# A three-stage transformer tower on one core: the first 320 places of its event order taken from another table

### What is the reference?

```python
hashed = (input_ids + 1)[None] * primes[:, None, None] % NUM_BUCKETS
emb = ...                                # 8 tables x 24 channels
h = layernorm(emb) * ln_scale + ln_bias
# attention, 12 heads of 16 channels, on layernorm(h)
attn = softmax(q @ k.T * D ** -0.5)
out = (attn @ v) @ proj_w.T + proj_b
t = out / norm(out)                      # per head
sim = softmax(where(t @ t.T * 10 < 0, -inf, t @ t.T * 10))
out2 = (sim @ v) @ proj_w.T + proj_b
h = h + out2
# feed forward: top 2 of 8 experts for each token, gelu, weights w1, w2
h = h + moe(layernorm(h))
```

### What was edited?

The diff moves places in the table `PLACE` and nothing else: no instruction is added or removed, and from place 326 on both lists are the same. Of the table, a few lines:

```diff
     ('load_sim',): (
-        293, 308, 324, 329, 333, 336, 354, 365, 371, 374, 376, 410, 477, 480, 493, 496, 497, 502, 546, 549, 562, 566,
+        314, 320, 325, 329, 333, 336, 354, 365, 371, 374, 376, 410, 477, 480, 493, 496, 497, 502, 546, 549, 562, 566,
...
     ('save', 0): (
-        139, 185, 239, 304, 361, 439, 534, 614, 705, 782, 860, 915),
+        142, 191, 243, 298, 361, 439, 534, 614, 705, 782, 860, 915),
```

More of the change, by code:

```diff
@@ L154 @@
     ('embed_norm', 'stats'): (
-        0, 19, 64, 199),
+        0, 10, 60, 179),
     ('embed_norm', 'moments'): (
-        1, 22, 70, 200),
+        1, 16, 65, 207),
+    ('embed_norm', 'rstd'): (
+        2, 27, 72, 231),
+    ('embed_norm', 'centre'): (
+        3, 34, 82, 233),
     ('load_qk',): (
[2 rows of a table removed]
[2 rows of a table added]
         334, 351, 364, 369, 377, 378, 462, 474, 479, 500, 512, 514, 541, 542, 545, 547, 570, 576, 617, 619, 621, 625,
         641, 654),
[L163 to L166, removed]
     ('embed_norm', 'affine'): (
-        7, 35, 88, 242),
+        7, 37, 91, 245),
     ('attn_stats', 'stats'): (
-        8, 38, 105, 254),
+        8, 38, 96, 260),
     ('attn_stats', 'moments'): (
-        11, 39, 122, 270),
+        9, 41, 108, 266),
     ('attn_stats', 'rstd'): (
-        12, 43, 149, 325),
+        11, 44, 148, 272),
+    ('attn_norm',): (
+        13, 45, 175, 341),
     ('x_transpose',): (
-        20, 25, 56, 63, 201, 206, 350, 353),
-    ('attn_norm',): (
-        21, 44, 165, 341),
+        14, 18, 53, 64, 205, 212, 350, 353),
     ('q_proj',): (
-        30, 65, 219, 398),
+        24, 67, 218, 398),
+    ('mid', 'q_proj'): (
+        26, 74, 224, 420),
     ('k_proj',): (
-        32, 73, 224, 413),
-    ('mid', 'q_proj'): (
-        33, 71, 236, 420),
+        33, 71, 222, 413),
+    ('c_proj',): (
+        35, 80, 234, 424),
     ('mid', 'k_proj'): (
-        34, 75, 249, 422),
-    ('c_proj',): (
-        36, 80, 231, 424),
+        36, 78, 226, 422),
     ('v_proj',): (
-        40, 42, 83, 91, 243, 250, 509, 521),
+        39, 43, 84, 92, 242, 249, 509, 521),
     ('mid', 'c_proj'): (
-        41, 109, 255, 432),
+        40, 89, 241, 432),
     ('max_unit',): (
[5 rows of a table removed]
[5 rows of a table added]
         403, 408, 412, 415, 421, 425, 431, 434, 440, 444, 448, 453, 459, 464, 470, 473, 483, 487, 494, 506, 513, 517,
@@ L203 @@
     ('max_row',): (
-        67, 114, 160, 223, 264, 326, 389, 489, 557, 650, 734, 819),
+        70, 115, 164, 216, 268, 326, 389, 489, 557, 650, 734, 819),
     ('exp_unit',): (
[4 rows of a table removed]
[4 rows of a table added]
         399, 400, 401, 405, 409, 414, 423, 426, 430, 436, 442, 447, 449, 452, 457, 466, 469, 476, 482, 486, 495, 503,
@@ L219 @@
     ('save', 0): (
-        139, 185, 239, 304, 361, 439, 534, 614, 705, 782, 860, 915),
+        142, 191, 243, 298, 361, 439, 534, 614, 705, 782, 860, 915),
     ('normalise', 0): (
-        174, 196, 247, 311, 370, 446, 540, 631, 711, 803, 875, 917),
+        159, 198, 250, 312, 370, 446, 540, 631, 711, 803, 875, 917),
     ('o_transpose', 0): (
-        259, 263, 456, 458, 719, 726, 922, 924),
+        261, 264, 456, 458, 719, 726, 922, 924),
     ('proj_norm',): (
-        271, 276, 472, 485, 747, 750, 938, 946),
+        277, 281, 472, 485, 747, 750, 938, 946),
     ('unit_tokens', 'squares'): (
-        280, 488, 751, 945),
+        283, 488, 751, 945),
     ('unit_tokens', 'rstd'): (
-        290, 498, 761, 947),
+        294, 498, 761, 947),
+    ('unit_tokens', 'scale'): (
+        306, 531, 788, 951),
     ('load_sim',): (
[1 row of a table removed]
[1 row of a table added]
         581, 609, 612, 618, 624, 632, 672, 684, 694, 700, 723, 724, 727, 756, 776, 809, 821, 822, 825, 834, 845, 852,
@@ L235 @@
         1026, 1041, 1056, 1058, 1061, 1063, 1072),
-    ('unit_tokens', 'scale'): (
-        305, 531, 788, 951),
     ('t_transpose',): (
-        315, 323, 556, 560, 801, 802, 955, 958),
+        316, 324, 556, 560, 801, 802, 955, 958),
     ('mid', 't_transpose'): (
```

### What did one profiled run look like?

The page is one execution under the profiler, slowest core; times in us unless marked ns, Lnnn a source line. Parts: engine busy times, 40 slices in busy tenths (PEclk is TensorE's granted clock), DMA queues, the critical chain, the costliest instruction groups (busy, mean ns, idle before and its releaser), DMA issues.

```text
span 603.4 us, 11968 instructions
## 1 busy us (share of the span) xinstructions
PE 527.3 (87%) x3532; PEld 322.1 (53%) x3533; DVE 428.4 (71%) x927; ACT 336.7 (56%) x790; POOL 225.4 (37%) x282
## 2 busy tenths in 40 slices
PE   0558899995999999999997998779999999999991
PEld 0224223532335323444253333468998999999990
DVE  3579998794888999898669989966666444334420
ACT  1123676774788798788987877224423334423430
POOL 6892230423350234201411420031355666666542
PEclk9989999996999999999999999867999999999996
DMA  4282151129231348321314459387133333233321
GB/s 117 57 123 54 32 84 22 33 54 128 52 59 25 58 73 106 49 67 23 76 30 94 93 67 297 92 259 238 26 49 53 56 53 57 46 52 54 45 28 20
DMA packets 42252, 45.24 MB, mean 75 GB/s; under 512 B 10419, under 2 KB 37045, under 8 KB 42198
## 3 DMA queue, kind: packets, MB, share of 16 engines
q0 software_dynamic: 12864, 19.97, 19.5%
q1 hardware_dynamic: 29334, 24.62, 18.6%
HBM read 17.88 MB, written 7.70 MB: 42 GB/s over the span
## 4 chain that ended last, share of the span: by engine, by line
PE 61%; DVE 18%; issue 6%; POOL 5%; DMA 4%; ACT 3%; DVEq 1%; SPq 1%; POOLq 0%; ACTq 0%
PE psum L1400 11%; PE psum L1541 10%; PE psum L1518 8%; DVE MX L1187 6%; PE psum L1461 5%; PE psum L1468 5%; PE psum L1453 5%; PE psum L1525 4%; PE psum L1490 4%; DVE arena L1201 3%; POOL H L668 3%; PE psum L1425 2%; PE psum L1437 2%; DMA result<-T,slot_dest 2%; ACT arena L828 2%
## 5 line engine op out<-in xcount | busy, mean ns | idle before, releaser
L828 ACT ACTIVATE arena<-psum 128x512 f32<-128x512 f32 x384 | 205.4, 615 | 50.4 <-PE psum L1461 28.1
L1187 DVE TENSOR_REDUCE MX<-psum 128x1 f32<-128x512 f32 x192 | 123.0, 679 | 20.9 <-PE psum L1453 20.3
L1201 DVE SCALAR_TENSOR_TENSOR arena<-arena 128x1024 f32<-128x1024 f32 x96 | 116.9, 1238 | 10.3 <-ACT arena L828 10.1
L1400 PE MATMUL psum<-arena 128*17 128x512 f32 x768 | 102.7, 607 | 6.2 <-DVE arena L1201 3.9
L730 POOL DMA_INDIRECT result<-T,slot_dest x39 | 64.8, 1662 | 62.0 <-DVE T L1317 59.8
L573 POOL DMA_DIRECT2D KS<-arena x72 | 36.8, 513 | 118.8 <-ACT arena L809 54.9
L1468 PE MATMUL psum<-KS,QS 96*128 96x512 bf16 x192 | 65.9, 385 | 1.1 <-ACT arena L828 0.9
L712 POOL DMA_INDIRECT xg_sb<-x_rows,slot_token x39 | 39.6, 1016 | 69.8 <-DVE slot_token L1122 38.0
L861 ACT ACTIVATE arena<-psum,b_sb 128x128 f32<-128x128 f32 x120 | 32.2, 397 | 58.1 <-PE psum L1525 58.1
L1518 PE MATMUL psum<-O,arena 128*128 128x128 f32 x468 | 58.9, 284 | 2.0 <-DVE O L942 1.4
L1461 PE MATMUL psum<-arena,late_stacks 98*128 98x512 bf16 x144 | 52.6, 387 | 8.1 <-DMA arena<-MRM 6.5
(11 more groups left out here) (223 smaller groups left out, 756.8 us busy)
## 6 DMA issues: line engine op xcount, KB each, us to landing
late_stacks<-arena POOLq DMA_DIRECT2D x72, 64.0 KB, 3.8
QS<-arena SPq DMA_DIRECT2D x72, 64.0 KB, 3.5
KS<-arena POOLq DMA_DIRECT2D x72, 64.0 KB, 3.6
arena<-w SPq DMA_DIRECT2D x8, 576.0 KB, 9.3
arena<-arena SPq DMA_DIRECT2D x54, 64.0 KB, 3.7
arena<-w SPq DMA_DIRECT2D x8, 384.0 KB, 7.6
x_rows<-X SPq DMA_DIRECT2D x4, 384.0 KB, 3.9
result<-H SPq DMA_DIRECT2D x4, 384.0 KB, 5.0
```

The costliest lines, as they stand in the source:

```text
L828: act.activation((P1, P2)[ps][:, n % PRING, :], s, ACT.Exp, scale=(QSCALE, SIM_SCALE)[ps]).then_inc(done, 1)
L1187: dve.tensor_reduce(MX[:, g % 2, CT * i + c:CT * i + c + 1], slot(k), AX_X, ALU.max).then_inc(freed[k % RING], 1)
L1201: dve.scalar_tensor_tensor(p, p, 1.0, p, ALU.is_ge, ALU.mult).then_inc(masked, 1)
L1400: last = pe.matmul(acc[ps][32 * i:32 * i + VW, :], V[b][:, c, GH * (g % GB) + i, :], (P1, P2)[ps][:, n % PRING, :], start=c == 0, stop=c = ...
```

### How long did it take before?

| | us |
|---|---|
| median of 3 runs (602.66 to 604.29) | 602.94 |
| the profiled execution | 605.13 |
| its span, first to last instruction | 603.4 |
| TensorE busy (87%) | 527.3 |
| VectorE busy (71%) | 428.4 |
| ScalarE busy (56%) | 336.7 |
| GpSimd busy (37%) | 225.4 |

### What was predicted before the run?

The prediction took TensorE's wait for the late row-maximum DMA `MRM` of group 5, and the low clock behind it, as the bound; 6.5 + 1.9 - 0.5 = 7.9 us took 602.94 to 595.0 us, range 592 to 601.

### Did it help?

Faster: a run takes 0.82% less time than it did.

| us | before | after |
|---|---|---|
| median of 7 runs each | 602.98 (600.28 to 604.34) | 598.06 (596.73 to 599.20) |
| the profiled execution | 605.13 | 599.07 |
| its span | 603.4 | 597.3 |

The ratio is 0.9918 with a 95% interval of 0.9896 to 0.9940: faster by 4.9 us, between 3.6 and 6.3. The profiled pair differs by 6.1 us, because the profiled execution of before lies 2.2 us above its median and that of after 1.0.

The account below looks back on a forecast made before the run.

Parts of the forecast that it names:

- The wait: At `exp_unit(5,0,0)`: TensorE's 6.52 us wait for the `MRM` DMA goes whole; only 2.2 us if landing stays 7.86.
- The signs: Early group-7 loads, `MRM` issued at 135 to 137 us, landing under 4, no long wait, clock 1.00, line 1468 at 144-146.
- The two causes named: `MRM`, written at 135.07 us, was issued only at 137.91, and its 4 KB passed through a queue full of 64 KB loads.
- The clock behind the wait: From 145.9 to 152.2 us: without the long wait the granted clock does not fall, saving 1.9 us.
- `save(3)`: On ScalarE, `save` of group 3 ahead of its `pv`: a loss of 0.5 us, between 2.4 lost and 0.6 gained.
- The rest of the front: Norm parts, projections, `pv` and loads moved a few places before 131.5 us: costed at nothing, 1.5 us each side.
- The sign given for it: In the rest of the front, anything that goes wrong would show as idle TensorE.
- The sum: Whole kernel: 6.5 + 1.9 - 0.5 = 7.9 us, from a median of 602.94 to 595.0 us.
- The row did not land late: Rival at `MRM` of group 5: issued 2.2 us earlier but landing in 5 to 8 us; about 600 us, chance 0.10.
- the wait moves to `sim_unit(0,0,0)`: Rival at the first matmul of line 1468: operands from `t` land at 147 us, 3 us given back; 598 us, chance 0.10.
- The slower case: Rival: group 5's row stands behind three loads waiting for `t`; slower once `t` is 7.5 us late; 606 us, chance 0.08.
- The range of the forecast case: Whole kernel: a gain of 7.9 us, from 5 to 11 by the terms' ends, so 592 to 598 us; chance 0.62.

Follow-up runs that it names:

- the loads alone: Kernel before with only the first three loads of group 0's second softmax (`load_sim`) moved behind the loads of group 7, on both queues: 595.18 us, ratio 0.9874.
- the one with `save` besides: Kernel before with those three loads moved on both queues and `save` of group 3 three exponentials earlier on ScalarE: 594.62 us, ratio 0.9880.
- SyncE's queue alone: Kernel before with the same three loads moved behind those of group 7 on SyncE's queue only, GpSimd's order kept: 597.14 us, ratio 0.9896.
- GpSimd's alone: Kernel before with the same three loads moved behind those of group 7 on GpSimd's queue only, SyncE's order kept: 597.27 us, ratio 0.9916.

### Why was the prediction right, and where it was off?

The forecast was 595.0 us with a range of 592 to 601; the time is 598.06. Faster was right, and the mechanism was the forecast's. It won 4.9 us by the medians instead of 7.9.

*The wait (6.5 predicted).* Right, and settled. The signs came: the loads of group 7 at 125.9 us ahead of those of `t`, `MRM` landed in 1.8 us (2.6 taken), no wait of line 1461 for it, and the first matmul of line 1468 at 145.80. Only the issue of `MRM`, at 137.50, fell outside the 135 to 137 us given, since the front was late. The distance over the wait shrank by 6.69 us, and the loads alone give the same 6.68. The two causes named, a late issue and a full queue, are both real: either queue alone leaves a wait (2.02 and 1.53 us). What the prediction had wrong within this term is what fills the queue. It counted the loads ahead on SyncE's queue and on GpSimd's as one sum; in the two single-queue runs about as many loads are issued ahead of the row in sum (11 and 13 from 131 us on), and it lands after 5.6 and 2.9 us. The 11 go out over 4.2 us, from both queues, the 13 over 6.3 us, mostly from one. So the sum alone does not set the landing; that it is the pace of both queues together fits, and is not tested further.

The figure of the Trainium skill that spoke against the change ("DMA: Bandwidth & Descriptors", section "Anatomy of one DMA": about 2 us plus the bytes at 436 GB/s) made the 12 loads worth an estimated 1.8 us, and the whole change 3.5. The loads alone brought 7.7 us by the medians (602.87 to 595.18); the measurement decides.

*The clock behind the wait (1.9, ends 0 and 2.9).* Right: 2.26 us, and the granted clock is 1.00 up to 145.80. But its base is not firm: the second profile of before, with the same wait of 6.52 us, spent 1.18 us less on that stretch.

*`save(3)` (-0.5, ends -2.4 and +0.6).* Right in sign and within its ends: 0.2 us. ScalarE's wait there was 1.83 us, below the bound of 2.4, and TensorE passed on little of it.

*The rest of the front (0, within 1.5 to each side).* This is the step that failed: "I cost it at nothing: before 56 us the same loads and projections come first, and after it TensorE covers the moves." It cost 1.81 us in the first profile and 1.46 in the second, of which 0.2 is `save` and, in the first, 0.41 the scatter of the start. The kernel with one event moved back shows the main part: 1.0 to 1.2 us hang on the first `pv` of group 0, 8 places later than before. The premise was that TensorE covers the moves since it is busy 41.35 of 43.5 us. But VectorE was as full, with 41.42 us in that stretch, and what mattered was which TensorE work stood beside VectorE's long `affine`. The sign given for it, idle TensorE, does not tell the loss: from 56.5 to 100 us TensorE is busy 40.08 of 43.5 us in the changed kernel and 40.13 with the early `pv`. The loss showed as granted clock, since slow matmuls count as busy. (Of the loads of group 6, which the prediction has ahead of `max_row(4)`, only three of six on each queue are; no run ties a cost to them.)

*The sum.* 6.69 + 2.26 - 1.81 = 7.14 us at `sim_unit(0,0,0)` against 7.9, and 6.1 us in the profiled spans. The way from there to the 4.9 of the medians was not traced; the spread between executions is wide enough for it. The 17 runs of before in the first set of experiments reach from 599.77 to 605.42 us, and the part behind the last matmul of line 1468, the same code in every kernel, took 215.9 to 220.4 us in the twelve profiles. The range of the forecast case, 5 to 11 us, does not follow from its ends: added up they reach from a loss of 1.7 to a gain of 11.5 us.

*The rivals.* The row did not land late. The time is that of "the wait moves to `sim_unit(0,0,0)`" (598), but not its mechanism: the row at 145.80 has no wait. The slower case did not come: the loads of `t` started at 133.44 instead of 131.53, 1.91 us later, far from the 7.5 at which it would have decided.

*A better kernel.* The loads alone (595.18) and the changed table with the old first 159 places (594.95) both have a lower median than the changed kernel, as has the one with `save` besides (594.62). Against the changed kernel the intervals of the ratios still overlap a little (0.9910, 0.9902 and 0.9917 at their upper ends, 0.9896 at its lower); that the loads alone are better rests on the timelines, with 8.92 us won at `sim_unit(0,0,0)` instead of 7.14. These three are not told apart by their intervals.

### What carries over to other kernels?

When a tiny transfer on which the busiest engine waits lands late, look at everything that the queues issue in the microseconds ahead of it, on all queues, and move what could have gone earlier into a stretch in which the DMA engines are idle. Of a large reordering, find the few events that pay: here three events gave the gain, and one other took about 1 us back. And when two engines are both near full, ask of each moved step what it stood beside: moving a matmul out of the time in which VectorE could not free PSUM cost about 1 us here, most of it through the clock that TensorE lost behind the wait.

### What did the runs show of the hardware that was not expected?

- The granted clock after the same wait is not the same in each execution: behind a wait of 2.4 us it was 1.00 or 0.64 in one kernel. A wait of 2.02 us (SyncE's queue alone) left it at 1.00, one of 1.53 us (GpSimd's alone) was followed by 0.54 from 141 to 143 us, and the part behind the wait shrank by 2.71 us in the one and 1.24 in the other. At 66 us, on the other hand, all four profiles with a wait of 1.68 us show the fall.
- The 4 KB row of group 5 took from 1.7 us (the loads alone) to 7.9 on the same queue. Nine loads of 64 KB ahead of it on its own queue left it at 2.9 us; three there and a busy second queue made it 5.6.
